# Two attentions of a two-layer network: first weights loaded a stage earlier, and a fixed bank table with deeper look-ahead

## Chip, cores, metric

One NeuronCore of a Trainium2 chip. The metric is the device time of one execution in microseconds (us). The program is written by hand: every engine (TensorE, VectorE, ScalarE, GpSimd, and SyncE, which issues transfers) has its own instruction list in order, and semaphores tie them together. A stage is a block of such lists. Between stages all engines meet at a barrier and the stage's semaphores are cleared.

## What is computed

Two layers, each: layer norm with scale and shift from a condition vector, attention, gated residual, norm, feed-forward, gated residual. Batch 2, 512 tokens, width 512. Layer 0 has 32 query heads of 128 over 8 key heads and an expert feed-forward; layer 1 has 32 heads of 16 and a mixture of low-rank experts.

```python
mod = (_silu(c) @ wmod).reshape(2, 6, 1, -1)
sa, ca, ga, sb, cb, gb = (mod[:, i] for i in range(6))
h = _layernorm(x) * (1 + ca) + sa
x = x + ga * attn(h)            # causal softmax attention, q and k rotated
h = _layernorm(x) * (1 + cb) + sb
x = x + gb * ffn(h)
```

Matrix products that need fp32 accuracy are three products of split operands, high x high, high x low and low x high (lines 99 to 101). To split a weight, ScalarE copies it rounded (high) and GpSimd subtracts (low).

## The kernel before

**First stage** (from line 1970). SyncE loads the condition vector, half of x, the eight chunks of the first two modulation pieces, the other half of x and then the 16 chunks of the last four pieces (256 KB each). VectorE computes the norm's statistics (L275 to L292) and the low parts of the norm's output (L301), and between them the first modulation rows and columns (L176, L185, L186). At its end it does the second modulation rows, the gates (L191 to L196) and the second columns. TensorE does the products (L157), small turns (L169) and the norm's transposes (L337); ScalarE roots (L307), scale and shift (L321) and high parts (L345). SyncE waits for the gates, stores them to HBM (L1996) and waits until the store has landed, since the gates' buffer goes with the stage. `Norm.act` issues the roots first where `roots_first` is set, and else each root ahead of its batch.

**First attention** (`layer0_attention`). Its weights come through a ring `raw` of four buffers in 256 KB chunks (L531), after the table of rotations (L525). Chunk c waits until chunk c-4 is split. ScalarE makes the high part (L660), GpSimd the low part (L544). The first projection waits for the first split, and VectorE's first rotation (L731, L733) for the table. The output is accumulated in `g.y`.

**Second attention** (`layer1_attention`). It runs over 16 groups of four heads. For a group n:
- Q and K are turned by TensorE (L1514) and copied by ScalarE to `q_t` (L1600) and `k_t` (L1606).
- S: scores query by key in three parts, S0, S1, S2 (L1525). VectorE masks them and takes each row's maximum into `g.q1` (L1645).
- M: q with the maxima in a spare column is turned and copied (L1612).
- T: flipped scores, key by query, less the maximum, in three parts (L1536). ScalarE takes exponentials (L1593, exp0 to exp2 below), GpSimd clears the future part of the diagonal blocks (L1679).
- V0 to V3: products with the values by key tile (L1546), in the order 0, 1, 3, 2. ScalarE copies the sum (L1618); BACK turns it (L1555); VectorE divides (L1653, L1658).

The loop's round p has S of group p+1, M and T of p, V0, V1, V3 of p, V2 and BACK of p-1, and Q and K of p+2. PSUM has eight banks. One is fixed for the value sum, the other seven are given out in turn in the order of `SEQUENCE`, so a fill takes the bank that was given out seven places before, and waits until it was read.

```python
RING, out_bank = 7, g.bank[7]
SEQUENCE = (("S", 1, 0), ("M", 0, 0), ("T", 0, 0), ("S", 1, 1), ("T", 0, 1), ("BACK", -1, 0), ("Q", 2, 0),
            ("K", 2, 0), ("S", 1, 2), ("T", 0, 2))
```

`emptied_at` tells the count of which semaphore says that a fill's bank has been read, and `free_at` collects these for each fill. A fill of S or T takes four banks, one for each head.

Of the kernel before, what the change touches and what calls it, by code (L numbers as in the profile page):

```python
# [21 lines left out]
P = 128  # L22
# [199 lines left out]
class Norm:  # L222
# [209 lines left out]
def layer0_attention(nc, g, chunks, wv_chunks, rope, rows_in):  # L432
    with ExitStack() as ctx:
# [3 lines left out]
        RAW = 4  # L437
        raw = sb("raw", [P, RAW, 512])
        wq = [sb(f"wq_{p}", [P, REP, KT, HD0], F32R) for p in ("hi", "lo")]
        wk = [sb(f"wk_{p}", [P, KT, HD0], F32R) for p in ("hi", "lo")]  # L440
        wv = [sb(f"wv_{p}", [P, KT, 2 * HD0], F32R) for p in ("hi", "lo")]
# [10 lines left out]
        table = sb("table", [P, 2, T])  # L452
# [6 lines left out]

        raw_in = [sem(f"raw_in{r}") for r in range(RAW)]  # L460
        table_in = sem("table_in")
        noughts = sem("noughts")
        names = ("raw_hi", "split", "scores", "maxed", "exped", "rsummed", "normed", "turned_mm", "pt_hi_done",
                 "pt_done", "pv", "o_hi_done", "o_done", "out_mm", "proj_mm", "rotated", "roped",
                 "qk_hi_done", "qk_done", "v_mm", "v_hi_done")
        s_ = {n: sem(n) for n in names}
# [4 lines left out]
        weights = weight_order(first, rest)  # L471
        MM = ("PROJ", "V", "OUT")
# [44 lines left out]
        def with_weights(pieces):  # L517
            items = [(at, 1, part, op) for at, part, op in pieces] + [(at, 0, "split", w) for at, w in weights]
            return [x[2:] for x in sorted(items, key=lambda x: x[:2])]
# [204 lines left out]
        def _(dve):  # L724
# [64 lines left out]
            dve.wait_ge(table_in, 16)  # L789
# [646 lines left out]
def layer1_attention(nc, g):  # L1436
# [3 lines left out]
    with ExitStack() as ctx:  # L1440
# [23 lines left out]
        RING, out_bank = 7, g.bank[7]  # L1464
        SEQUENCE = (("S", 1, 0), ("M", 0, 0), ("T", 0, 0), ("S", 1, 1), ("T", 0, 1), ("BACK", -1, 0), ("Q", 2, 0),
                    ("K", 2, 0), ("S", 1, 2), ("T", 0, 2))

        def emptied_at(kind, n, part, i):
# [6 lines left out]
            return {"M": "m_taken", "BACK": "normed", "Q": "q_taken", "K": "k_taken"}[kind], n + 1  # L1475

        bank_of, free_at, user, place = {}, {}, {}, 0
        for p in range(-2, FOURS + 1):
# [12 lines left out]
        def bank(kind, n, part=0, i=0):  # L1491
            return bank_of[kind, n, part, i]
# [698 lines left out]
```

## Time and profile before

| | us |
|---|---|
| median of 3 runs (lowest, highest) | 1615.0 (1613.07, 1621.01) |
| the profiled execution | 1612.5 |
| its span | 1610.8 |
| TensorE busy | 1359.8 (84%) |
| VectorE busy | 876.7 (54%) |
| ScalarE busy | 793.9 (49%) |
| GpSimd busy | 496.7 (31%) |

The span is from the first to the last instruction; some 1.7 us of the execution lie around it. "PE" in a row is a matmul, "PEld" a weight load, DVE VectorE, ACT ScalarE, POOL GpSimd, SPq SyncE's queue. The mean granted clock of TensorE is 0.947 of full.

### The profile page before, as it was taken

The page shows a single profiled execution, that of the slowest core. Times are in us where ns is not written, and L with a number is a line of the kernel's source. Part 1 is how long each engine was busy: PE and PEld are TensorE (multiplying, and loading weights), DVE is VectorE, ACT ScalarE, POOL GpSimd, SP SyncE. Part 2 cuts the span into 40 slices and gives each one's busy share as a digit, 9 for nine tenths or more (in the row PEclk, how much of TensorE's full clock was granted, in tenths as well). Part 3 has the DMA queues.
Part 4 walks back from the last instruction along what each step waited for, and adds up shares of the span by engine and source line. Part 5 has one row for each costly group of instructions (what it writes and reads, how often), then busy time and mean ns, then how long its engine had stood idle before and what let it go on. Part 6 is the DMA issues. An engine that isn't in the chain of part 4 may idle for free. (4 is left out here: it accounts for less than half of the span.)

```text
span 1610.8 us, 22459 instructions
## 1 busy us (share of the span) xinstructions
PE 1359.8 (84%) x7516; PEld 1009.5 (63%) x7516; DVE 876.7 (54%) x2379; ACT 793.9 (49%) x1794; POOL 496.7 (31%) x488
## 2 busy tenths in 40 slices
PE   3799999999999999999975999995199777777588
PEld 1578788887888778887763736662177333333466
DVE  5566666666666666676655521113733655553444
ACT  3376766767667666676662312321241555554131
POOL 0652532534334343342300041124182111112340
PEclk9899999999999999999998799998599999998889
DMA  6210100101001010034003645544200000000201
GB/s 214 87 53 14 46 14 8 53 14 47 14 8 53 14 47 14 14 118 139 1 1 132 257 150 173 180 135 153 98 1 1 2 1 1 1 1 27 72 7 46
DMA packets 51955, 97.03 MB, mean 60 GB/s; under 512 B 7261, under 2 KB 15725, under 8 KB 51843
## 3 DMA queue, kind: packets, MB, share of 16 engines
q1 hardware_dynamic: 46003, 78.76, 14.7%
q0 software_dynamic: 5120, 16.78, 2.9%
q8 instruction: 62, 1.02, 0.3%
q14 instruction: 50, 0.41, 0.1%
q10 hardware_dynamic: 720, 0.06, 0.0%
HBM read 72.51 MB, written 23.08 MB: 59 GB/s over the span
## 5 line engine op out<-in xcount | busy, mean ns | idle before, releaser
L551 POOL TENSOR_TENSOR a_turned<-a_by_cos,a_by_sin 128x512 f32<-128x512 f32 x80 | 102.9, 1286 | 407.3 <-DVE a_by_sin L733 407.3
L691 ACT ACTIVATE a_probs<-a_probs,a_negmax 128x128 f32<-128x128 f32 (+3 forms) x256 | 143.1, 559 | 124.4 <-DVE a_negmax L750 123.1
L1645 DVE CUSTOM_DVE_ANT_0 banks<-banks,shade 128x128 f32<-128x128 f32 (+3 forms) x256 | 117.2, 527 | 86.0 <-PE banks L1525 86.0
L750 DVE CUSTOM_DVE_ANT_0 a_probs<-banks,shade 128x128 f32<-128x128 f32 (+3 forms) x256 | 124.6, 487 | 71.3 <-PE banks L101 67.9
L699 ACT ACTIVATE a_probs<-a_probs,a_rsum 128x128 f32<-128x128 f32 (+3 forms) x256 | 140.8, 550 | 0.0
L766 DVE TENSOR_TENSOR a_pt_lo<-banks,a_pt_hi 128x512 fp32r<-128x512 f32 x160 | 105.3, 682 | 35.0 <-ACT a_pt_hi L706 34.5
L1593 ACT ACTIVATE a_probs<-banks 128x512 f32<-128x512 f32 (+1 forms) x192 | 85.5, 532 | 73.7 <-PE banks L1536 73.7
L733 DVE TENSOR_TENSOR a_by_sin<-a_plain,a_table 64x512 f32<-64x512 f32 x160 | 119.1, 745 | 2.2
L99 PE MATMUL banks<-a_wo_hi,a_o_hi 128*128 128x512 f32 x256 | 106.8, 417 | 15.0 <-issue 15.0
L557 POOL TENSOR_TENSOR a_qk_lo<-a_turned,a_qk_hi 128x512 fp32r<-128x512 f32 x80 | 105.4, 1321 | 25.1 <-ACT a_qk_hi L676 25.1
L760 DVE RECIPROCAL a_rsum<-a_rowsum 128x1 f32<-128x1 f32 x256 | 42.0, 164 | 121.2 <-ACT a_probs L691 118.0
L1679 POOL TENSOR_SCALAR_AFFINE_SELECT a_probs<-a_probs 128x512 f32<-128x512 f32 x64 | 39.8, 634 | 210.7 <-ACT a_probs L1593 210.7
L626 PE MATMUL banks<-ident,a_probs 128*128 128x128 f32 x640 | 90.1, 276 | 14.9 <-ACT a_probs L699 14.9
L99 PE MATMUL banks<-h_hi_attention,a_wq_hi 128*128 128x512 f32 x256 | 102.1, 399 | 0.0
L101 PE MATMUL banks<-a_wo_hi,a_o_lo 128*128 128x512 f32 x256 | 101.3, 396 | 0.0
L100 PE MATMUL banks<-a_wo_lo,a_o_hi 128*128 128x512 f32 x256 | 101.1, 395 | 0.0
L101 PE MATMUL banks<-h_hi_attention,a_wq_lo 128*128 128x512 f32 x256 | 101.1, 395 | 0.0
L100 PE MATMUL banks<-h_lo_attention,a_wq_hi 128*128 128x512 f32 x256 | 101.0, 395 | 0.0
L706 ACT ACTIVATE a_pt_hi<-banks 128x512 fp32r<-128x512 f32 x160 | 89.0, 582 | 9.5 <-PE banks L626 9.5
L731 DVE TENSOR_TENSOR a_by_cos<-a_plain,a_table 128x512 f32<-128x512 f32 x80 | 67.1, 839 | 46.3 <-ACT a_plain L667 40.6
L626 PEld LDWEIGHTS banks<-ident,a_probs 128*128 128x128 f32 x640 | 73.3, 141 | 25.7 <-ACT a_probs L699 18.9
L99 PE MATMUL banks<-a_qk_hi 128*128 128x128 f32 (+3 forms) x256 | 80.7, 315 | 4.5 <-POOL a_qk_lo L557 4.5
(316 smaller groups left out, 3361.5 us busy)
## 6 DMA issues: line engine op xcount, KB each, us to landing
a_raw<-in_chunks SPq DMA_DIRECT2D x72, 256.0 KB, 2.7
rows_in<-a_nought SPq DMA_DIRECT2D x64, 128.0 KB, 1.9
w<-in_w SPq DMA_DIRECT2D x16, 512.0 KB, 8.3
xs<-rows_in SPq DMA_DIRECT2D x32, 256.0 KB, 2.6
rows_out<-e_prod POOLq DMA_DIRECT2D x32, 256.0 KB, 2.7
wmod_first<-in_wmod SPq DMA_DIRECT2D x24, 256.0 KB, 7.0
w<-in_w SPq DMA_DIRECT2D x16, 256.0 KB, 9.4
k<-in_l_chunks SPq DMA_DIRECT2D x16, 256.0 KB, 5.0
```

Source lines behind the costliest of these rows:

```text
L99: pe.matmul(out, lh, rh, start=start, stop=False)
L100: pe.matmul(out, lh, rl, start=False, stop=False)
L101: return pe.matmul(out, ll, rh, start=False, stop=stop)
L551: pool.tensor_tensor(turned[:, n % 2, :], by_cos[:, :], by_sin[:, :], ALU.add).then_inc(s_["roped"], 1)
L557: pool.tensor_tensor(qk[1][:, s % 2, x, :], turned[:, n % 2, :], qk[0][:, s % 2, x, :].bitcast(F32), ALU.subtract).then_inc(s_["qk_done"], 1)
L626: mm = pe.transpose(turn_banks[n % 2][:, h * P:(h + 1) * P], probs[:, unit_of(s, u) % 2, h, j * P:(j + 1) * P], g.ident[:, :])
L691: act.activation(p_, p_, ACT.Exp, scale=-1.0, bias=negmax[:, n % ring:n % ring + 1], accum_out=rowsum[:, n % ring:n % ring + 1]).then_inc( ...
L699: act.activation(p_, p_, ACT.Copy, scale=rsum[:, n % ring:n % ring + 1]).then_inc(s_["normed"], 1)
L733: last = dve.tensor_tensor(by_sin[z:z + half, :], plain[a:a + half, n % 2, :], table[a:a + half, 1, :], ALU.mult)
L750: dve.tensor_tensor_reduce(out=probs[:, unit % 2, h, 0:w], in0=score_banks[n % 3][:, 0:w], in1=g.shade[:, TT * P - w:], scale=-1.0, scalar ...
L766: dve.tensor_tensor(pt[1][:, n % 2, :], turn_banks[n % 2][:, :], pt[0][:, n % 2, :].bitcast(F32), ALU.subtract).then_inc(s_["pt_done"], 1)
L1645: dve.tensor_tensor_reduce(out=unmasked, in0=unmasked, in1=g.shade[:, TT * P - w:], scale=-1.0, scalar=-NEG, op0=ALU.add, op1=ALU.min, acc ...
```

## The change

First stage and first attention:
- A new class `FirstWeights` holds the weight ring, the split weights of K, Q and V and the rotation table. It is made ahead of the first stage and lives through the attention.
- SyncE loads the ring's four chunks and the table in the first stage, between the second half of x and the last 16 modulation chunks.
- ScalarE makes the high parts of the first two chunks (K and the first Q) at the end of its list there, GpSimd the low parts. The attention's lists begin with the third chunk, and SyncE's with the fifth.
- The gates lie in a corner of `g.y`. SyncE issues their store and doesn't wait for it. VectorE waits for it ahead of its first rotation, and the next norm stage's SyncE ahead of reading the gates back.
- A second group of semaphores is cleared after the attention.
- `Norm.act` issues the first batch's root ahead of its wait for the modulation, in every case. In its callers the order of instructions is what it was.

Second attention: a table `BANKS` says which banks each kind of fill uses, in every group, with all eight in use. The round p has S of group p+2, K of p+3, Q of p+4, M and T of p+1, V0, V3, V1 of p, V2 and BACK of p-1; before, no fill was more than two groups ahead. The order of each engine's list follows.

```diff
     def act(self, act, roots_first=False):
         g = self.g
+        self.act_root(act, 0)
         if roots_first:
-            for b in range(B):
-                self.act_root(act, b)
+            self.act_root(act, 1)
         if self.mod_ready is not None:
             act.wait_ge(*self.mod_ready)
         for b in range(B):
-            if not roots_first:
+            if b and not roots_first:
                 self.act_root(act, b)
...
+class FirstWeights:
...
+    RAW, SPLIT = 4, 2
...
+    def load(self, sync):
+        for c in range(self.RAW):
+            sync.dma_start(self.raw[:, c, :], self.srcs[c]).then_inc(self.raw_in[c], 16)
+        sync.dma_start(self.table[:, :, :], self.rope).then_inc(self.table_in, 16)
...
+    def high(self, act, c):
+        hi, _, src = self.views(c)
+        act.wait_ge(self.raw_in[c], 16)
+        act.activation(hi, src, ACT.Copy).then_inc(self.raw_hi, 1)
+
+    def low(self, pool, c):
+        hi, lo, src = self.views(c)
+        pool.wait_ge(self.raw_hi, c + 1)
+        pool.tensor_tensor(lo, src, hi.bitcast(F32), ALU.subtract).then_inc(self.split, 1)
...
-            sync.dma_start(table[:, :, :], rope).then_inc(table_in, 16)
             for c, (_, (what, which, of)) in enumerate(weights):
-                if c >= RAW:
-                    sync.wait_ge(s_["split"], c - RAW + 1)
+                if c < RAW:
+                    continue
+                sync.wait_ge(s_["split"], c - RAW + 1)
...
-            dve.wait_ge(table_in, 16)
+            dve.wait_ge(begun.table_in, 16)
+            dve.wait_ge(g.stored, 16)
...
-        RING, out_bank = 7, g.bank[7]
-        SEQUENCE = (("S", 1, 0), ("M", 0, 0), ("T", 0, 0), ("S", 1, 1), ("T", 0, 1), ("BACK", -1, 0), ("Q", 2, 0),
-                    ("K", 2, 0), ("S", 1, 2), ("T", 0, 2))
+        BANKS = {("S", 0): (7, 3, 4, 6), ("S", 1): (7, 0, 1, 3), ("S", 2): (5, 7, 6, 4),
+                 ("T", 0): (2, 4, 6, 5), ("T", 1): (1, 2, 0, 3), ("T", 2): (3, 1, 5, 0),
+                 ("M", 0): (5,), ("BACK", 0): (7,), ("Q", 0): (1,), ("K", 0): (0,), ("V", 0): (2,)}
+        SEQUENCE = (("S", 2, 0), ("K", 3, 0), ("M", 1, 0), ("S", 2, 1), ("T", 1, 0), ("BACK", -1, 0), ("T", 1, 1),
+                    ("S", 2, 2), ("Q", 4, 0), ("V", 0, 0), ("T", 1, 2))
+        PERIODS = range(-4, FOURS + 1)
...
+            for p in PERIODS:
+                scored, turned = 0 <= p + 2 < FOURS, 0 <= p + 1 < FOURS
+                if scored:
+                    score(p + 2, 0)
+                if 0 <= p + 3 < FOURS:
+                    turn(g.k1, p + 3, "K", "k_turned")
+                if 0 <= p - 1:
                     values(p - 1, 2, True)
+                if turned:
+                    pe.wait_ge(s_["maxed"], emptied_at("S", p + 1, 2, HG - 1)[1])
+                    turn(g.q1, p + 1, "M", "m_turned")
+                if scored:
+                    score(p + 2, 1)
+                if turned:
+                    flipped(p + 1, 0)
+                if 0 <= p - 1:
                     back(p - 1)
+                if turned:
+                    flipped(p + 1, 1)
+                if scored:
+                    score(p + 2, 2)
+                if p + 4 < FOURS:
+                    turn(g.q1, p + 4, "Q", "q_turned")
+                if 0 <= p < FOURS:
                     values(p, 0, False)
+                    values(p, 3, False)
+                if turned:
+                    flipped(p + 1, 2)
+                if 0 <= p < FOURS:
                     values(p, 1, False)
...
+            for p in PERIODS:
+                turned = 0 <= p + 1 < FOURS
+                if 0 <= p + 3 < FOURS:
+                    take_k(p + 3)
+                if 0 <= p - 1:
                     take_out(p - 1)
+                if turned:
+                    take_m(p + 1)
+                    exponential(p + 1, 0)
+                    exponential(p + 1, 1)
+                if p + 4 < FOURS:
+                    take_q(p + 4)
+                if turned:
+                    exponential(p + 1, 2)
...
             def _(sync):
                 ...
                 norm.load(sync, range(TT, NT))
+                begun.load(sync)
...
-                sync.dma_start(a["gate0"], gate[0:B, :, :]).then_inc(stored, 16)
-                sync.wait_ge(stored, 16)
+                sync.dma_start(a["gate0"], gate).then_inc(g.stored, 16)
...
+                pool.wait_ge(norm.normed, NT)
+                for c in range(begun.SPLIT):
+                    begun.low(pool, c)
...
                 norm.act(act, roots_first=True)
+                for c in range(begun.SPLIT):
+                    begun.high(act, c)
```

VectorE's list in the second attention has, in round p, the maxima of S0 and S1 of group p+2, the division of p-1 and the maxima of S2 of p+2; before, the same with p+1.

## Rows read from the trace of the kernel before

**Rows 1.** Busy time by stretch (count), TensorE's clock, DMA share, GB/s.
```profile
100.00:200.00 100.00, 93.11 (x486) 78.49 (x485) 66.00 (x167) 67.66 (x160) 42.21 (x34) 1.00 0.10 30
...
1336.40:1350.50 14.10, 10.68 (x113) 5.12 (x113) 8.19 (x34) 7.52 (x16) 2.46 (x5) 1.00 0.01 1
```

**Rows 2.** Second attention, first and last instructions; start, length, and M's copies.
```profile
1242.18 0.64 PE L1514 MATMUL banks<-ident,q 128*128 128x128 f32 x4 [1.69 <-PEq L86]
...
L1612 ACT ACTIVATE a_q_m<-banks x16: 597/597/597, 1254.0 to 1463.1; 128x512 f32<-128x512 f32 x16
...
1472.04 0.64 PE L1546 MATMUL banks<-a_probs,v 128*32 128x256 f32 x8 [0.66 <-POOL a_probs L1679]
...
1475.69 1.94 PE L1715 MATMUL banks<-ident,y 128*128 128x128 f32 x8 [1.57 <-PEq L86]
```

**Rows 3.** Order of time, one group: start, length, instruction, idle time before it.
```profile
1336.37 0.94 PE L1525 MATMUL banks<-a_k_t,a_q_t 32*128 32x128 f32 x16 [0.34 <-ACT a_probs L1593]
...
1338.89 1.14 PE L1536 MATMUL banks<-a_q_m,a_k_t 32*128 32x512 f32 x8 [0.99 <-DVE q L1645]
...
1339.85 0.15 DVE L1645 DVE_READ_ACCUMULATOR2_ANT q<- 128x1 f32 x1
...
1340.14 2.06 ACT L1593 ACTIVATE a_probs<-banks 128x512 f32<-128x512 f32 x4 [1.61 <-PE banks L1536]
...
1340.88 0.93 PE L1525 MATMUL banks<-a_k_t,a_q_t 32*128 32x384 f32 x8 [0.29 <-ACT a_probs L1593]
...
1342.64 1.15 PE L1536 MATMUL banks<-a_q_m,a_k_t 32*128 32x384 f32 x16 [0.83 <-DVE q L1645]
...
1343.90 0.14 DVE L1645 DVE_READ_ACCUMULATOR2_ANT q<- 128x1 f32 x1
...
1346.33 1.14 PE L1525 MATMUL banks<-a_k_t,a_q_t 32*128 32x512 f32 x8
...
1348.44 0.71 PE L1536 MATMUL banks<-a_q_m,a_k_t 32*128 32x256 f32 x8 [0.97 <-DVE q L1645]
...
1349.21 1.21 ACT L1593 ACTIVATE a_probs<-banks 128x256 f32<-128x256 f32 x4 [2.13 <-PE banks L1536]
...
1350.10 0.14 DVE L1645 DVE_READ_ACCUMULATOR2_ANT q<- 128x1 f32 x1
...
1350.50 0.94 PE L1525 MATMUL banks<-a_k_t,a_q_t 32*128 32x128 f32 x16 [0.34 <-ACT a_probs L1593]
```

**Rows 4.** Busy time by stretch, first stage; the last two columns are DMA's.
```profile
5.00:25.00 20.00, 9.70 (x48) 4.67 (x48) 13.11 (x40) 3.87 (x8) 0.00 (x0) 1.00 1.03 378
25.00:30.00 5.00, 4.29 (x36) 1.55 (x36) 2.93 (x5) 5.00 (x10) 0.00 (x0) 1.00 0.02 7
```

**Rows 5.** Order of time, end of the first stage and start of the attention.
```profile
26.13 3.64 PE L157 MATMUL banks<-wmod_first,m_silu_c 128*32 128x512 f32 x32
...
31.88 0.69 DVE L176 COPY m_row<-banks 128x512 f32<-128x512 f32 x1
...
35.64 0.31 SPq L1996 DMA_DIRECT2D gate_scratch<-gate_first  x1
...
35.85 0.17 DVE L186 TENSOR_SCALAR mod<-banks 128x8 f32<-128x8 f32 x1
...
38.23 0.35 SPq L525 DMA_DIRECT2D a_table<-in_rope  x1
...
46.07 0.80 PE L99 MATMUL banks<-h_hi_attention,a_wk_hi 128*128 128x512 f32 x1 [12.99 <-POOL a_wk_lo L544]
```

**Rows 6.** Order of time, the first two rotations on VectorE.
```profile
52.74 1.32 DVE L731 TENSOR_TENSOR a_by_cos<-a_plain,a_table 128x512 f32<-128x512 f32 x1 [16.73 <-ACT a_plain L667]
...
56.95 0.69 DVE L731 TENSOR_TENSOR a_by_cos<-a_plain,a_table 128x512 f32<-128x512 f32 x1 [1.48 <-POOL a_turned L551]
```

**Rows 7.** Closings of stages: SP's drain at 37.4; barriers of two closings in a row.
```profile
L86 SPq DRAIN  x1: 7/7/7, 37.4 to 37.4; - x1
...
L86 SPq EVENT_SEMAPHORE  x2: 17/17/17, 1135.9 to 1136.4; - x2
```

More of the change, by code:

```diff
@@ L436, in layer0_attention @@
         sem = lambda n: g.sem(f"a0_{n}")
[L437 to L441, printed above, removed]
+        RAW = begun.RAW
+        raw, wq, wk, wv, table = begun.raw, begun.wq, begun.wk, begun.wv, begun.table
         wo = [sb(f"wo_{p}", [P, REP, D], F32R) for p in ("hi", "lo")]
@@ L471, in layer0_attention @@
         weights = weight_order(first, rest)
+        assert tuple(w for _, w in weights[:RAW]) == begun.ORDER
         MM = ("PROJ", "V", "OUT")
@@ L517, in with_weights @@
         def with_weights(pieces):
-            items = [(at, 1, part, op) for at, part, op in pieces] + [(at, 0, "split", w) for at, w in weights]
+            items = [(at, 1, part, op) for at, part, op in pieces] + [(at, 0, "split", w) for at, w in weights[begun.SPLIT:]]
             return [x[2:] for x in sorted(items, key=lambda x: x[:2])]
@@ L1474, in emptied_at @@
                 return "exped", (n * len(T_PARTS) + part) * HG + i + 1
-            return {"M": "m_taken", "BACK": "normed", "Q": "q_taken", "K": "k_taken"}[kind], n + 1
-        bank_of, free_at, user, place = {}, {}, {}, 0
-        for p in range(-2, FOURS + 1):
+            return {"M": "m_taken", "BACK": "normed", "Q": "q_taken", "K": "k_taken", "V": "out_t"}[kind], n + 1
+        free_at, user = {}, {}
+        for p in PERIODS:
             for kind, ahead, part in SEQUENCE:
@@ L1482, in layer1_attention, with bank @@
                     free_at[fill] = {}
-                    for i in range(HG if kind in "ST" else 1):
-                        bank_of[(*fill, i)] = place % RING
-                        if place % RING in user:
-                            name, count = emptied_at(*user[place % RING])
+                    for i, own in enumerate(BANKS[kind, part]):
+                        if own in user:
+                            name, count = emptied_at(*user[own])
                             free_at[fill][name] = max(count, free_at[fill].get(name, 0))
-                        user[place % RING] = (*fill, i)
-                        place += 1
-        def bank(kind, n, part=0, i=0):
-            return bank_of[kind, n, part, i]
+                        user[own] = (*fill, i)
+        def bank(kind, part=0, i=0):
+            return BANKS[kind, part][i]
         def rows(i):
@@ L1524, in score @@
                     for i in range(HG):
-                        mm = pe.matmul(g.wide[:, bank("S", n, part, i), S_COL[u]:S_COL[u] + (u + 1) * P],
+                        mm = pe.matmul(g.wide[:, bank("S", part, i), S_COL[u]:S_COL[u] + (u + 1) * P],
                                        q_t[rows(i), n % 2, u * P:(u + 1) * P],
@@ L1535, in flipped @@
                     for i in range(HG):
-                        mm = pe.matmul(g.wide[:, bank("T", n, part, i), T_COL[j]:T_COL[j] + T - j * P],
+                        mm = pe.matmul(g.wide[:, bank("T", part, i), T_COL[j]:T_COL[j] + T - j * P],
                                        k_t[rows(i), n % 3, j * P:(j + 1) * P],
@@ L1554, in back @@
                 for t in range(TT):
[L1555 removed]
+                    mm = pe.transpose(g.wide[:, bank("BACK"), t * P:(t + 1) * P], out_t[:, t, :], g.ident[:, :])
                 mm.then_inc(s_["back"], 1)
[L1558 to L1582 removed]
@@ L1650, in finish @@
             def finish(n):
-                out = g.bank[bank("BACK", n)].rearrange("p (t h d) -> p t h d", t=TT, h=HG)
+                out = g.bank[bank("BACK")].rearrange("p (t h d) -> p t h d", t=TT, h=HG)
                 dve.wait_ge(s_["back"], n + 1)
@@ L1660, in finish @@
                    .then_inc(s_["normed"], 1)
-            for p in range(-2, FOURS + 1):
-                nxt, old = 0 <= p + 1 < FOURS, 0 <= p - 1
-                if nxt:
-                    maxima(p + 1, 0)
-                    maxima(p + 1, 1)
-                if old:
+            for p in PERIODS:
+                scored = 0 <= p + 2 < FOURS
+                if scored:
+                    maxima(p + 2, 0)
+                    maxima(p + 2, 1)
+                if 0 <= p - 1:
                     finish(p - 1)
-                if nxt:
-                    maxima(p + 1, 2)
+                if scored:
+                    maxima(p + 2, 2)
         @block.gpsimd
@@ L1967, in build @@
         g.ready = ctx.enter_context(nc.semaphore("ready"))
-        g.cleared = ctx.enter_context(nc.semaphore("cleared"))
+        g.cleared, g.stored = (ctx.enter_context(nc.semaphore(n)) for n in ("cleared", "stored"))
         part = ctx.enter_context(ExitStack())
         operands(part, "attention0")
+        g.sem = semaphores(nc, part)
+        begun = FirstWeights(nc, part, g, a["chunks"], a["wv_chunks"], a["rope"])
         with ExitStack() as ph:
```

89 lines of the change are left out of this document (33 added, 56 removed).

## The prediction, made blind

> **What bounds the kernel now.** I read the busy time by stretch first. In the first attention TensorE is busy 93.1 of 100 us at full clock, while VectorE and ScalarE have a third of their time left [rows 1]. Microseconds saved before it are therefore kept behind it. In one head group of the second attention (14.1 us) TensorE is busy 10.7, VectorE 8.2, ScalarE 7.5 and GpSimd 2.5 us: no engine is full, so waits set the time [rows 1]. That stage runs from 1242.18 to 1475.69, 233.5 us [rows 2].
>
> The order of time of one group shows these waits [rows 3]. S0, S1, S2 are the three score parts, T0, T1, T2 the flipped ones, M, K, Q, BACK the turns and V0 to V3 the value products. TensorE sits idle 0.34 before S0, 0.99 before T0, 0.29 before S1, 0.83 before T1 and 0.97 before T2: 3.42 us of 14.13 (S0 to S0). T0 stands right behind M, and the copy of M (0.60) has to lie between. T1 stands right behind S1, so it waits for VectorE's first maximum there and for all of exp0. T2 stands right behind S2 and waits for its first maximum. Those are waits between neighbours in one queue, which a different order can fill.
>
> At the start, DMA is full from 5 to 25 us at 378 GB/s and empty behind it [rows 4]. The second modulation product starts at 26.13, VectorE takes its rows at 31.88 because it was busy until then, and ends at 36.02 [rows 5]. The store of the gates is issued at 35.64 and the stage waits for it, so the next opens at 38.23. There the table and the first weights are only loaded, copied and split: the first projection starts at 46.07, 7.84 us later [rows 5].
>
> **First stage.** What it removes: behind the opening, the load of 0.5 MB of table and of the chunks, the copy and the split. All the first projection asks for is now ready. What it adds:
> - DMA: 4 chunks of 256 KB and 512 KB of table, 1.57 MB, are queued ahead of the 16 last modulation chunks. At 378 GB/s [rows 4] that is 4.2 us, so the last lands near 29.3 instead of 25.1. SP's five more issues hide behind the full DMA engines. The first eight modulation chunks and all of x are queued ahead of them, and the norm is not touched. The second product then starts at 29.3, not 26.13, and its 32 matmuls (3.64, [rows 5]) last to 33.0. Bounds: 0 late, if the engines take them beside each other, and 5.
> - ScalarE: two copies of 0.6 behind the norm's last, with nothing waiting for it. GpSimd: two splits of some 1.3 (an estimate from the rotation in [rows 6], which ran beside one) from about 31.9 to 34.4; GpSimd is idle there. TensorE waits for neither.
> - VectorE takes the rows at 33.0 instead of 31.88 and ends 4.14 later, as before, at 37.2, plus up to twice 0.63 for the splits beside it; I take 0.3: 37.5.
> - The wait for the store goes. From VectorE's end to an opening without such a wait I take 0.85, which is what lay between SP's drain behind the store at 37.4 [rows 7] and 38.23. The bound is 0.8 to 1.0. VectorE of the next stage gets the wait in its place, ahead of its first rotation. That one starts 6.7 us behind the first matmul (52.74 against 46.07), the store lands 2 us behind its issue: covered.
>
> So the first projection starts at 37.5 + 0.85 = 38.3, against 46.07: 7.7 us saved (bounds 6.5 and 9.2). Behind it come the third and fourth chunk (already in the ring) and then three more, whose loads start with the stage; GpSimd splits five instead of seven ahead of the first rotation. The projection from cold clock takes about 5 us in both, so I expect no new wait. One semaphore group more is cleared behind the attention. Where two such closings stand in a row, their barriers pass at 1135.9 and 1136.4, so one more costs 0.5 [rows 7]. **Net: 7.2 us.** The reordering in the norm's ScalarE part changes no order in any caller: the first stage still does both roots first, and the others have no modulation wait there. I cost it at nothing.
>
> A row on the port: a rotation's product took 1.32 beside a GpSimd split and 0.69 without one [rows 6]. The Trainium skill says why (SBUF — State Buffer, "SBUF: two separate sides"): a VectorE instruction with two SBUF operands and a GpSimd instruction that reads SBUF exclude each other for a whole instruction. By that rule the gate chain would stand still for the rest of one split and the stage would end 0.7 later instead of 0.3; that speaks against the splits there, for 0.4 us of the sum.
>
> **Second attention.** The same instructions run; only bank, order and look-ahead change. I lay out one group from the start of S0 as 0, with lengths from [rows 3]. TensorE's are those of its rows less 0.07 of pipeline, which the next part overlaps: S0 and S1 0.87, T0, T1 and S2 1.07, T2 0.65. The turns (0.5 each) and V2 0.55, V0 1.0, V3 0.25, V1 0.75 are my split of what these leave of its 10.35 without waits. The others: from a part's first matmul to its last maximum 3.63 for S0, 3.16 for S1 and 3.91 for S2; the exponentials 2.07, 2.07 and 1.21; 0.11 for a handover.
> - S0 0 to 0.87, K, V2 and M behind it to 2.43. S1 needs the first two of four heads' maxima of S0 (bank 7 and 3) and the copy of K: 2.50. Its idle time is 0.07.
> - T0 needs all maxima of S0 (banks 4 and 6): 3.63 + 0.11 = 3.74. M's copy is done at 3.2 behind those of K and of the output on ScalarE. Idle 0.38. T0 ends at 4.88, exp0 runs 4.99 to 7.06.
> - BACK follows at 4.81. T1 needs all maxima of S1: VectorE starts these at 3.50 and needs 2.17 (3.16 less 0.99 of matmuls and handover), so 5.67 + 0.12 = 5.79. Idle 0.39. exp1 runs 7.05 to 9.12.
> - S2 needs all of exp0 (bank 5) and BACK's output taken (6.4): 7.17. Idle 0.30. Its maxima are done at 11.07.
> - Q, V0, V3 fill TensorE to 9.98. T2 needs all of exp1 (9.23) and Q's copy (9.70): no wait. V1 ends at 11.38. exp2 runs 10.8 to 12.0; K of the next group asks for it at 12.25.
> - The next S0 asks for all maxima of S2 (11.19) and the first of exp2 (11.26). It starts at 11.38.
>
> So one group takes **11.4 us** instead of 14.13, with 1.1 of idle time instead of 3.4. It is an unstable figure: the loop S0, T0, exp0, S2, maxima, S0 has 11.19, just 0.2 below TensorE's own chain. Any handover longer than 0.11 in it comes out in full. The bounds are TensorE without a wait, 14.13 - 3.42 - five pipeline tails of 0.07 = 10.35, and the order before, 14.13.
>
> Ends of the stage: one more group is in flight. Group 1's S0 waits for all maxima of group 0, which follow one another on VectorE: opening to the first S0 1.9, then 3.63, 2.17 and 2.70, so 10.5 us. Before, M's first copy was at 11.8 [rows 2]; now T0 comes at 14.2. Then fifteen groups have scores in them: 11.2, 11.3 and thirteen of 11.38, to 181.0. In the last, without scores, T0 comes at 1.9, exp1 ends at 7.2, V1 of the last but one at 8.95, then V2, its copy and BACK to 10.9, three value parts of the last to 12.95, then V2 and what follows it, 3.65 as before (1472.04 to 1475.69, [rows 2]): 16.6. Together 10.5 + 170.5 + 16.6 = 197.6, against 233.5: **35.9 us.**
>
> **Sum.** 35.9 + 7.2 = 43.1. The profiled execution takes 1612.5, so 1569.4; the median, 1615.0, is 2.5 above it: **1572.**
>
> **Rivals.**
> 1. The loop through both engines is longer than I made it: six handovers with 0.2 more each, or a VectorE part held up by PSUM turns. Group 12.4, 15 groups, so 15 us more: 1587. For it: 0.2 of slack. Against it: the same handovers show 0.1 in [rows 3].
> 2. TensorE closes its gaps (group 10.4): 15 us less, 1557. It would need S2 not to wait for exp0.
> 3. Two of the old waits come back in another place, for instance ScalarE, whose queue has the copies of K, output and M ahead of exp0, comes late to T0: group 13.5, 1572 + 31 = 1603.
> 4. **Slower than before:** the fixed table chains everything. If S1 waited for all of S0's maxima, T1 for S1's, and so on, a group would be S0 3.74 + S1 3.27 + T1 and exp1 3.4 + T2 and exp2 2.1 + S2 4.03 = 16.5 us, 1572 + 15 x 5.1 = 1649. It decides above 14.25 us a group (11.38 + 43.1 / 15). Against it: S1 asks for two of four heads, and exp1 lies beside S2.
>
> That the first stage gives nothing (weights late) would add 7 to each.
>
> **Chances.** Forecast 0.62 (own range 1563 to 1580: group 11.1 to 11.8, first stage 5.5 to 9), rival 1 0.20, rival 2 0.10, rival 3 0.05, rival 4 0.03. The range runs from 1560, where TensorE closes most gaps, to 1588, where rival 1 lies. About 0.5% (8 us) is what a measurement of this kernel can tell from no change: faster by more than that 0.95, within 0.02, slower 0.03.
>
> **What would show it.** The first projection at 38.3; the second modulation product at 29.3; a stage opening about 0.9 behind VectorE's last; the second attention 198 us long with S0 every 11.4 us; idle time of 0.3 to 0.4 before T0, T1 and S2, none before T2. Wrong would be: T2 idle (then exp1 or Q's copy is late), S0 waiting for VectorE (rival 1), a clock below full in the second attention, where it is 1.00 now [rows 1].

## The result, with the profile after

The changed kernel takes 1576.7 us (median, 1576.2 to 1578.0), against 1614.4 for the kernel before, measured again beside it: ratio 0.976, 95% interval 0.973 to 0.979. That is 37.6 us less, where 43 were forecast. The profiled executions are 1612.5 before and 1578.0 after, with spans of 1610.8 and 1576.2. One execution of a later run, with the first part alone, ran at a granted clock of 0.82 throughout and took 1698.9 us; it is left out of that run's numbers. The next paragraphs divide the 34.6 us of span.

**First stage.** By stretch (busy time and count of PE, PEld, DVE, ACT, POOL, then TensorE's granted clock, DMA share, GB/s), the kernel after:

```profile
5.00:25.00 20.00, 9.03 (x48) 4.57 (x48) 13.20 (x40) 3.93 (x8) 0.00 (x0) 1.00 1.05 387
25.00:30.00 5.00, 0.66 (x4) 0.42 (x4) 2.93 (x5) 5.00 (x10) 0.00 (x0) 0.92 0.80 295
30.00:35.00 5.00, 4.94 (x24) 1.35 (x28) 1.40 (x3) 2.12 (x5) 2.50 (x2) 0.50 0.00 0
```

And in order of time (start, length, instruction, idle time before it):

```profile
30.06 6.58 PE L157 MATMUL banks<-wmod_first,m_silu_c 128*32 128x512 f32 x32 [4.05 <-DMA wmod_first<-in_wmod]
...
36.70 0.69 DVE L176 COPY m_row<-banks 128x512 f32<-128x512 f32 x1 [4.81 <-PE banks L157]
...
40.68 0.17 DVE L186 TENSOR_SCALAR mod<-banks 128x8 f32<-128x8 f32 x1
...
42.15 0.77 PE L99 MATMUL banks<-h_hi_attention,a_wk_hi 128*128 128x512 f32 x1 [4.24 <-PEq L86]
```

The transfer now runs on between 25 and 30 us at 295 GB/s, where it was at 7 [rows 4]. TensorE sits idle for 4.05 us until the last modulation chunk lands; its granted clock is 0.92 on average between 25 and 30 us and 0.50 (1.2 GHz) between 30 and 35, and the same 32 matmuls take 6.58 us instead of 3.64 [rows 5]. VectorE now waits 4.81 us for them. The first projection starts at 42.15 instead of 46.07: 3.9 saved. The copy and the first weights are indeed out of the way: no GpSimd wait stands ahead of it any more.

**Between the attentions.** The 3.9 shrink. The first attention's last add stands at 865.16 instead of 868.76 (3.6 kept). Behind it come the two copies of gate rows; the rows of after, then of before, on VectorE:

```profile
865.16 0.69 DVE L817 TENSOR_TENSOR y<-banks,y 128x512 f32<-128x512 f32 x1 [3.10 <-PE banks L101]
870.65 0.69 DVE L219 COPY rows_out<-banks 128x512 f32<-128x512 f32 x1 [4.79 <-PE banks L213]
872.35 0.69 DVE L219 COPY rows_out<-banks 128x512 f32<-128x512 f32 x1 [1.01 <-PE banks L213]
```

```profile
868.76 0.69 DVE L783 TENSOR_TENSOR y<-banks,y 128x512 f32<-128x512 f32 x1 [3.12 <-PE banks L101]
873.03 0.69 DVE L219 COPY rows_out<-banks 128x512 f32<-128x512 f32 x1 [3.58 <-PE banks L213]
873.93 0.69 DVE L219 COPY rows_out<-banks 128x512 f32<-128x512 f32 x1 [0.21 <-PE banks L213]
```

From the add to the second copy it is 7.19 us after and 5.17 before: 2.0 of the 3.6 are gone. The second closing is 0.4 of that: SyncE issues the gates' load 1.96 us behind the add instead of 1.59. The other 1.6 is the clock: the four products of the gate rows now take 3.63 us instead of 2.02, at a granted clock of 0.50 from 869 us on, and the copies stand 1.7 apart instead of 0.9. The second attention opens at 1240.42 instead of 1242.18 [rows 2]: 1.8 us of the first part are left.

**Second attention.** One group after, whole: TensorE in order of time, with the stretch of that group below it.

```profile
1331.96 0.94 PE L1561 MATMUL banks<-a_k_t,a_q_t 32*128 32x128 f32 x16
1332.83 0.66 PE L1550 MATMUL banks<-ident,k 128*128 128x128 f32 x4
1333.41 0.64 PE L1582 MATMUL banks<-a_probs,v 128*32 128x256 f32 x8
1333.98 0.66 PE L1550 MATMUL banks<-ident,q 128*128 128x128 f32 x4
1334.57 0.93 PE L1561 MATMUL banks<-a_k_t,a_q_t 32*128 32x384 f32 x8
1335.85 1.14 PE L1572 MATMUL banks<-a_q_m,a_k_t 32*128 32x512 f32 x8 [0.35 <-DVE q L1684]
1336.92 0.66 PE L1591 MATMUL banks<-ident,a_out_t 128*128 128x128 f32 x4
1337.85 1.15 PE L1572 MATMUL banks<-a_q_m,a_k_t 32*128 32x384 f32 x16 [0.27 <-DVE q L1684]
1339.23 1.14 PE L1561 MATMUL banks<-a_k_t,a_q_t 32*128 32x512 f32 x8 [0.23 <-ACT a_probs L1632]
1340.30 0.66 PE L1550 MATMUL banks<-ident,q 128*128 128x128 f32 x4
1340.89 1.28 PE L1582 MATMUL banks<-a_probs,v 128*32 128x512 f32 x16
1342.10 0.71 PE L1572 MATMUL banks<-a_q_m,a_k_t 32*128 32x256 f32 x8
1342.75 0.85 PE L1582 MATMUL banks<-a_probs,v 128*32 128x384 f32 x8
1343.53 0.94 PE L1561 MATMUL banks<-a_k_t,a_q_t 32*128 32x128 f32 x16
```

```profile
1331.96:1343.53 11.57, 10.72 (x117) 5.04 (x113) 8.04 (x34) 7.48 (x18) 2.49 (x4) 1.00 0.01 1
```

The group takes 11.57 us instead of 14.13 [rows 3]. TensorE works as long as before (10.72, against 10.68 in [rows 1]); what went is idle time: 0.35 before T0, 0.27 before T1, 0.23 before S2, nothing before S0, S1 and T2, 0.85 in all instead of 3.42.

The rounds that open the stage are another matter. The first line is of before, the others of after:

```profile
1242.00:1254.60 12.60, 6.70 (x68) 3.93 (x68) 8.77 (x43) 2.78 (x6) 0.00 (x0) 1.00 0.00 0
```

```profile
1249.00:1252.00 3.00, 1.24 (x16) 0.65 (x16) 1.62 (x6) 0.00 (x0) 0.00 (x0) 0.86 0.00 0
1252.00:1255.00 3.00, 3.00 (x24) 2.24 (x23) 2.63 (x16) 1.54 (x3) 0.00 (x0) 0.57 0.00 0
```

The second group's S0 now comes behind 2.50 us of idle TensorE, and the granted clock falls to 0.57 of full between 1252 and 1255 us; before, the longest idle time in these rounds is 1.39 and the clock stays at 1.00. All twelve profiled executions with the new second attention show such a fall in the first 32 us of the stage, and the two with the old one do not. What sets it off no run isolates: the longest single wait there is 1.0 to 2.5 us, depending on the execution, so its length alone does not part the two. Here the stage is hardly longer for it. In the same kernel run again the clock averages 0.73 over 25 us, and the stage takes 201.7 us.

The stage's ends:

```profile
1240.42 0.63 PE L1550 MATMUL banks<-ident,q 128*128 128x128 f32 x4 [1.69 <-PEq L86]
...
1440.15 1.07 PE L1754 MATMUL banks<-ident,y 128*128 128x128 f32 x8 [1.58 <-PEq L86]
```

It is 199.7 us long instead of 233.5 [rows 2]: 33.8 saved. From there to the end it takes 136.05 instead of 135.1; here TensorE waits once, for 1.90, for GpSimd's split of the output weights. Over all runs this stretch took 132.3 to 136.1 us, so I don't count the 0.9 as an effect of the change. So the span's 34.6 are 1.8 + 33.8 - 0.9, to rounding. The medians say 3 more than the profiled executions do, as these lay 1.9 below one median and 1.3 above the other.

From the page after, the busy shares of the whole span:

```profile
PE 1361.2 (86%) x7516; PEld 1009.2 (64%) x7516; DVE 875.2 (56%) x2379; ACT 792.8 (50%) x1794; POOL 497.0 (32%) x488
```

### The profile page after: what moved, and what is told of

The parts are those of the page before. It is cut to its first block and busy times, and to the rows that moved or that the text cites. A ratio compares the mean times of both kernels' runs of the same rounds, so it can differ in the third digit from the quotient of the medians.

```text
span 1576.2 us, 22483 instructions
## 1 busy us (share of the span) xinstructions
PE 1361.2 (86%) x7516; PEld 1009.2 (64%) x7516; DVE 875.2 (56%) x2379; ACT 792.8 (50%) x1794; POOL 497.0 (32%) x488
## 5 line engine op out<-in xcount | busy, mean ns | idle before, releaser
L99 PE MATMUL banks<-a_pt_hi,a_v_hi 128*128 128x512 f32 x160 | 67.9, 424 | 19.5 <-DVE a_pt_lo L800 19.4
```

Of the source, the lines that this page charges most:

```text
L99: pe.matmul(out, lh, rh, start=start, stop=False)
```

## The experiments

The theory after the result: the second attention's gain is that of the new order and table, and TensorE's own chain now sets its group; the first part fell short because its DMA wait lets the clock fall. Ratios are to the kernel before, run beside each on the same chip.

**The two parts alone.** First, the kernel before with the second attention's function of the changed kernel:

```diff
-        RING, out_bank = 7, g.bank[7]
 ...
+        BANKS = {("S", 0): (7, 3, 4, 6), ("S", 1): (7, 0, 1, 3), ("S", 2): (5, 7, 6, 4),
 ...
```

> The changed kernel with the first stage and first attention of before; only the second attention is new. The traces of before and after differ by 33.8 us in that stage (233.5 against 199.7), the rest is an offset of the first part. If the parts add up as the traces say (the first part brings 3.9 us at the first projection, but 1.8 at the opening of the second attention), this takes about 1580 us, 33 to 36 below before. By the prediction's price of the first part (7.2 us) it would take 1584.

Measured: 1581.3 us, ratio 0.977 (0.974 to 0.980). The first projection starts at 45.74, near the 46.07 of before. This part alone brings nearly all.

Then the changed kernel with the old function of the second attention:

```diff
-        BANKS = {("S", 0): (7, 3, 4, 6), ("S", 1): (7, 0, 1, 3), ("S", 2): (5, 7, 6, 4),
 ...
+        RING, out_bank = 7, g.bank[7]
 ...
```

> The changed kernel with the second attention of before; only the first stage and first attention are new. As the traces read: first projection at 42.2, opening of the second attention 1.8 us earlier than before, time about 1612, hardly to be told from before. By the prediction (7.2 us) 1607.

Measured: 1609.1 us, ratio 0.996 (0.994 to 0.999). That lies between the two values expected and decides for neither. The product again:

```profile
30.39 5.09 PE L157 MATMUL banks<-wmod_first,m_silu_c 128*32 128x512 f32 x32 [4.05 <-DMA wmod_first<-in_wmod]
...
41.00 0.77 PE L99 MATMUL banks<-h_hi_attention,a_wk_hi 128*128 128x512 f32 x1 [4.24 <-PEq L86]
```

The wait is the same, the product 5.09 instead of 6.58: the granted clock is 0.50 between 30 and 32 us here and back at 1.00 from 34. The two ratios multiply to 0.973, and the changed kernel measured 0.976 (and 0.973 and 0.975 in later runs): within the noise the parts add up.

**Weights behind the modulation.** Ring and table are loaded behind the last modulation chunk:

```diff
-                begun.load(sync)
 ...
                         mod.load(sync, n, k)
+                begun.load(sync)
```

> The changed kernel with the ring and table loaded behind the last modulation chunk instead of ahead of the last 16. Theory: the 1.57 MB ahead make the second modulation product wait 4 us, TensorE's clock falls to half while it waits, and the product takes 6.6 instead of 3.6 us. Then here the product starts near 26.1 at full clock, VectorE takes the rows at 31.9, the opening comes near 37.4 and the first projection at 37.4 instead of 42.2: 4 to 5 us less, about 1572. Rival (the weights are what is late): chunks land only by 28 to 29 and the splits, at 31 to 34, would be late: no gain, 1577.

Measured: 1572.4 us, ratio 0.972 (0.969 to 0.974). The product starts at 26.82 and takes 3.64, the old length. But the chain behind it shows something new:

```profile
32.44 1.27 POOL L467 TENSOR_TENSOR a_wk_lo<-a_raw,a_wk_hi 128x512 fp32r<-128x512 f32 x1 [29.73 <-ACT a_wk_hi L462]
32.49 0.68 DVE L176 COPY m_row<-banks 128x512 f32<-128x512 f32 x1
33.21 0.78 DVE L191 TENSOR_SCALAR m_row<-m_row 64x512 f32<-64x512 f32 x1
...
33.66 1.45 POOL L467 TENSOR_TENSOR a_wq_lo<-a_raw,a_wq_hi 128x512 fp32r<-128x512 f32 x1
34.02 1.63 DVE L192 SCALAR_TENSOR_TENSOR m_row<-m_row 64x512 f32<-64x512 f32 x1
35.69 0.42 DVE L193 TENSOR_SCALAR m_row<-m_row 64x512 f32<-64x512 f32 x1
...
39.24 0.76 PE L99 MATMUL banks<-h_hi_attention,a_wk_hi 128*128 128x512 f32 x1 [5.55 <-PEq L86]
```

Beside GpSimd's two splits the gate steps take 0.78 and 1.63; in the changed kernel, whose splits end before them at 34.3, they take 0.42 and 0.68. That is 1.3 us on the chain, all of it from the overlap; the first projection, expected at 37.4, stands at 39.24 for this and for rows taken 0.6 later than expected. The Trainium skill (SBUF — State Buffer, "SBUF: two separate sides") says that a VectorE instruction in a two-port performance mode and a GpSimd instruction lock each other out of a shared pair of ports, and that one with two SBUF inputs does so with a GpSimd instruction that reads SBUF. The trace agrees: L192, with two SBUF inputs, takes 0.95 longer, where 1.09 of the split is still to run at its start, and the copy out of PSUM beside the first split keeps its 0.68. Even so, the first projection is 2.9 earlier than in the changed kernel's first profiled execution, and 1.6 earlier than in its next one (40.83).

**The same with one split at the start**, the other left to the attention's own list:

```diff
-                for c in range(begun.SPLIT):
-                    begun.low(pool, c)
+                begun.low(pool, 0)
```

> Ring and table loaded behind the last modulation chunk as in e3_ring_last, and of the two GpSimd splits only the first stays in the first stage; the second opens GpSimd's list in the attention. In e3_ring_last the gate steps L191 and L192 took 0.78 and 1.63 beside the splits instead of 0.42 and 0.68. Theory: without the second split L192 is back at 0.7, VectorE ends 0.95 earlier, and the first projection comes near 38.2 instead of 39.2, 4 us ahead of the changed kernel; the second split is needed only 5 us behind the first matmul and is hidden. Ratio to before 0.971 or a little less. Rival: the second projection waits for the split, nothing gained on e3.

Measured: 1575.8 us, ratio 0.973 (0.970 to 0.975). L192 takes 0.68 again, and the first projection is as early as it was in no other run, but the next gap is larger:

```profile
37.31 0.76 PE L99 MATMUL banks<-h_hi_attention,a_wk_hi 128*128 128x512 f32 x1 [4.38 <-PEq L86]
...
52.17 0.39 PE L99 MATMUL banks<-a_wv_hi,h_hi_attention 128*128 128x256 f32 x1 [2.57 <-DVE a_v_lo L774]
```

This second product on V's weights stands 14.86 us behind the first projection. In the changed kernel's three profiled executions that is 13.26, 13.26 and 13.15, whether TensorE waits 0.57 or 1.84 in front of it, and with the ring last 12.97, so TensorE does not set it. The deferred split (1.29) stands ahead of the other splits in GpSimd's list, which is the likely cause; no run isolates it. Against the changed kernel on the same chip, of 3.5 us at the first projection 1.9 are left at this product (54.09 there) and 1.0 at the attention's last add.

**The clock of the second product**, by 32 useless transposes that fill the wait:

```diff
                 norm.pe(pe)
+                for f in range(32):
+                    pe.transpose(g.bank[4][:, ...], norm.xn[:, f % NT, 0:P], g.ident[:, :])
                 mod.pe_rows(pe, 1)
```

> The changed kernel with 32 transposes of no use (their bank is read by nobody) between the norm's transposes and the second modulation product, so that TensorE is not idle while the last modulation chunks arrive. Theory (the clock that fell in the pause made the product take 6.6 us instead of 3.6): the clock stays full until the product, it takes 3.6 again from its start near 30.1, VectorE has the rows near 34 instead of 36.7, and the first projection comes about 2.5 us earlier (39.5), less what the GpSimd splits cost VectorE, beside which the gate steps now run. Rival (the product is slow since its last chunks still arrive): 6.6 us again, first projection at 42.

Measured: 1574.0 us, ratio 0.972 (0.969 to 0.974).

```profile
30.09 3.64 PE L157 MATMUL banks<-wmod_first,m_silu_c 128*32 128x512 f32 x32 [0.53 <-DMA wmod_first<-in_wmod]
...
39.24 0.77 PE L99 MATMUL banks<-h_hi_attention,a_wk_hi 128*128 128x512 f32 x1 [4.25 <-PEq L86]
```

The chunk lands as late as before, the granted clock stays at 1.00 up to and through the product, and the product is back at 3.64. The clock made the difference, and not chunks that were still arriving. The changed kernel itself, on this chip:

> The changed kernel as it is, as the measure for the runs beside it: about 1577, ratio 0.976.

Measured: 1576.2 us, ratio 0.973 (0.971 to 0.975). Product 30.27, 5.04 long; first projection 40.83, so 1.6 later than with the transposes, of which 0.9 is left at the attention's last add (864.13 against 863.21). The medians are 2.2 apart, and the intervals of their ratios overlap: the trace decides here, not the time.

**One closing instead of two.** I took the gate rows' half clock for a result of the second closing. The early semaphores are cleared with the attention's own, with one barrier less:

```diff
-def semaphores(nc, scope):
-    taken = []
+def semaphores(nc, scope, more=()):
+    taken = list(more)
 ...
-        g.sem = semaphores(nc, ctx)
+        g.sem = semaphores(nc, ctx, begun.sems)
```

> The changed kernel with the early semaphores cleared in the closing of the first attention, so that only one barrier stands behind it instead of two. The prediction's price: 0.4 to 0.5 us. Theory from the trace of after: the longer pause also lets TensorE's clock fall at 868.9, ahead of the four gate products (before it fell at 873.7, behind them), which costs 1.6 us more. Then 2 us less, 1574.7, and the second of the gate rows' copies follows the first by 0.9 us instead of 1.7.

Measured: 1577.3 us, ratio 0.975 (0.972 to 0.977). The price held: the gates' load is issued 1.59 us behind the add, as before, so 0.4 is won there, which the whole time can't show. The theory of the clock fell: the copies stand at 870.46 and 872.16, still 1.7 apart. Across the profiled executions it goes either way. With one closing the copies are 0.9 apart in the kernel before, and 1.7 with the second attention alone and in this run. With two they are 1.0 in three executions (the first part alone, the changed kernel run a second time, the ring last) and 1.7 in six, the changed kernel's first and third among them.

**Is it the idle time, then?** The transposes of before, and 14 more while TensorE waits for the gate's DMA:

```diff
+                for f in range(14):
+                    pe.transpose(g.bank[5][:, ...], g.ident[:, :], g.ident[:, :])
                 pe.wait_ge(gate_in, 16)
                 rows.pe(pe)
```

> The changed kernel with 32 useless transposes ahead of the second modulation product (as in the run with these alone) and 14 more at the head of TensorE's stream in the stage behind the first attention, while it waits for the gate's DMA. Theory, the gate rows' slow form is the clock that falls over that wait: their two copies 0.9 us apart and the first product 0.6 us, not 1.1, in every run; against the kernel with the first transposes alone 1.6 us less, about 1572.5. Rival, the clock there depends on something else than TensorE's idleness: copies 1.7 apart as before, no gain.

Measured: 1577.1 us (1569.8 to 1580.4), ratio 0.975 (0.973 to 0.978). On VectorE:

```profile
860.91 0.69 DVE L817 TENSOR_TENSOR y<-banks,y 128x512 f32<-128x512 f32 x1 [3.14 <-PE banks L101]
865.72 0.69 DVE L219 COPY rows_out<-banks 128x512 f32<-128x512 f32 x1 [4.12 <-PE banks L213]
866.58 0.69 DVE L219 COPY rows_out<-banks 128x512 f32<-128x512 f32 x1 [0.17 <-PE banks L213]
```

From the add to the second copy it takes 5.67 us, against 7.19, 5.84 and 7.41 in the changed kernel's three executions, with 0.9 between the copies, and the granted clock stays at 1.00 through the four products. That is what the theory says. It is not proven by it: two runs have these transposes, and of the twelve profiled executions without them four had the near copies too. The whole time does not show the 1.5 us: the runs of this one kernel lie 10 us apart, and the expected 1572.5 was missed.

**What sets the group in the second attention.** Q is turned twice, right behind S2:

```diff
                 if p + 4 < FOURS:
+                    emptied("Q", p + 4)
+                    for t in range(TT):
+                        pe.transpose(g.wide[:, bank("Q"), ...], g.q1[:, tile(p + 4, t), ...], g.ident[:, :])
                     turn(g.q1, p + 4, "Q", "q_turned")
```

> The changed kernel with each group's q turned twice into the same bank (four more 128x128 transposes a group, in the place of the first four). Theory, TensorE's own chain sets the group of the second attention: the turn's length comes back in full, group 11.57 -> about 12.0 to 12.2 us, q's copy and all of S0 to S2 as far apart as before, whole kernel +7 to +9 us. Rival, the loop of maxima, exponentials and turns sets it and TensorE's sum only fits in: the turn stands between S2's products and T2's, where T2 doesn't wait, so the waits before S0 to T1 shrink by as much and the group stays within 0.1 us, whole kernel +2 us at most.

Measured: 1581.3 us, ratio 0.977 (0.974 to 0.980).

```profile
1328.17 1.14 PE L1572 MATMUL banks<-a_q_m,a_k_t 32*128 32x512 f32 x8 [0.36 <-DVE q L1688]
...
1332.62 0.66 PE L1618 MATMUL banks<-ident,q 128*128 128x128 f32 x4
1333.11 0.60 PE L1550 MATMUL banks<-ident,q 128*128 128x128 f32 x4
...
1340.18 1.14 PE L1572 MATMUL banks<-a_q_m,a_k_t 32*128 32x512 f32 x8 [0.36 <-DVE q L1688]
```

T0 comes every 12.01 us instead of 11.57: the added work comes back in full, and the idle times (0.36, 0.27, 0.23) stay. The rival, by which the loop of maxima and exponentials leaves room for it, falls. Behind S2, then, TensorE's own queue leads to the next S0. Ahead of S2 it does not: T0 waits for S0's maxima and S2 for exp0, so the first 7.27 of the 11.57 us run through VectorE and ScalarE, and less work on TensorE there would only make its waits longer. The last sentence is read from the rows; no run tried it. The stage takes 206.0 us (1241.29 to 1447.28), against 199.8 in the changed kernel beside it: 6.2 more, near the 6.6 that fifteen groups make. The whole is 2.9 longer by the medians, less than the 7 to 9 expected; the time alone would not have decided it.

**Table or order.** The new order, but its eight banks given out in turn from a ring of seven, with one for the value products:

```diff
-        BANKS = {...}
+        RING, out_bank = 7, 7
 ...
+                    for i in range(HG if kind in "ST" else 1):
+                        bank_of[(*fill, i)] = place % RING
```

> The changed kernel with the new order and look-ahead, but with the banks given out as before: seven in turn and one fixed for the value sum. Laid out by hand with the same lengths: S1 has to wait for three of four heads' maxima (3.1), T0 for the first maximum of S1 (4.8), T1 for the second of exp0 (7.2), S2 for the first of exp1 (9.2), the next S0 for S2's maxima (13.2) and TensorE behind T2 (13.6): a group of about 13.4 instead of 11.6, about 27 us more than the changed kernel. Rival (look-ahead does it, the table is incidental): 11.6 to 12, at most 5 us more.

Measured: 1607.6 us, ratio 0.992 (0.989 to 0.995).

```profile
1316.87 0.93 PE L1561 MATMUL banks<-a_k_t,a_q_t 32*128 32x384 f32 x8 [0.47 <-DVE q L1684]
1318.58 1.14 PE L1572 MATMUL banks<-a_q_m,a_k_t 32*128 32x512 f32 x8 [0.78 <-issue]
...
1321.07 1.15 PE L1572 MATMUL banks<-a_q_m,a_k_t 32*128 32x384 f32 x16 [0.76 <-ACT a_probs L1632]
1322.92 1.14 PE L1561 MATMUL banks<-a_k_t,a_q_t 32*128 32x512 f32 x8 [0.71 <-ACT a_probs L1632]
```

The group is 13.50 us, 13.4 was expected. Idle time stands again before S1 (0.47), T0, T1 and S2 (0.7 to 0.8 each). In a settled group, order and look-ahead alone save 0.6 of 14.13; the table, which puts each part on the banks that come free first, saves the next 1.9.

The whole stage shows less than that. Here it is 233.1 us long, hardly less than the 233.5 of before, since its opening ran at half clock:

```profile
1258.00:1282.00 24.00, 18.75 (x108) 8.52 (x100) 8.25 (x36) 11.26 (x23) 3.18 (x6) 0.50 0.00 1
```

Two groups take 16.06 and 18.26 us there. This was one of the two slowest of six executions, which lie between 1599.0 and 1613.2.

**The best version,** from the runs above: ring and table last, and the 14 transposes ahead of the gate rows, with the changed kernel, unedited, beside it on the same chip.

```diff
-                begun.load(sync)
 ...
                         mod.load(sync, n, k)
+                begun.load(sync)
 ...
+                for f in range(14):
+                    pe.transpose(g.bank[5][:, ...], g.ident[:, :], g.ident[:, :])
                 pe.wait_ge(gate_in, 16)
```

> Ring and table loaded behind the last modulation chunk, and 14 useless transposes while TensorE waits for the gate's DMA behind the first attention. If the gains of both places stand: first projection at 39.2, gate rows 0.9 us apart, 3 to 5 us less than the changed kernel, 1571 to 1573, the fastest of the study. If the start's gain is lost in the first attention as with the late split: within 1.5 us of the changed kernel.

> The changed kernel itself, beside the three others on this chip: 1574 to 1578. The second modulation product at half clock for part or all of its length (5.0 to 6.6 us), the group of the second attention 11.57 us.

Measured: 1571.6 us (1569.7 to 1574.8), ratio 0.971 (0.969 to 0.974), and for the changed kernel 1578.4 us (1574.5 to 1580.4), ratio 0.975 (0.973 to 0.978). The first projection stands at 38.75 and 41.13, the gate rows' copies 0.85 and 1.71 apart. The new version is faster than both kernels by its median, 6.8 us below the changed kernel; the two intervals overlap a little. Ring last alone had 1572.4, so what the transposes add to it can't be told apart. The clock still takes some back: in the new version's profiled execution the second attention is 201.9 us long, against 199.8, at a clock of 0.74 over 25 us of its opening, against 0.93.

## Why the prediction was right or wrong

The time came out 4.7 us above the 1572 forecast, within the forecast's own range. The waits that each part was to remove did go; what the first part costs was mis-sized, above all by the clock, and the group of the second attention a little. The sign of being wrong "a clock below full in the second attention" did come, in the stage's opening rounds.

- **The second modulation product's length, "its 32 matmuls (3.64) last to 33.0": the step that failed.** It started at 30.06, not 29.3, and took 6.58 in the profiled execution, 5.0 to 6.5 in others. I carried the length over from a row at full clock and did not ask what the idle time in front of it does to the clock; with that time filled it is 3.64 again. The Trainium skill (TensorE: Matmul & The Clock Gate, "HAM oscillation — how this bites in real kernels") tells the same of a matmul kernel that waits for DMA between its products and starts the next one at the low clock; the trace agrees, with 6.58 against 3.64. That is 2.9 of the 3.8 us missing at the first projection, and the late start is 0.8 more: the last bytes move between 29.0 and 29.5 us, near the 29.3 forecast, and TensorE goes on only at 30.06. The opening's price was off as well: SP's drain came at 41.3, 0.45 behind VectorE's end, and the first projection 0.85 behind the drain, so 1.3 stood in place of 0.85. The 0.3 for the splits, which was not paid, nearly makes up for it.
- **"Net: 7.2", the first part kept behind the attention.** The attention itself kept 3.6 of 3.9, as forecast. The closing behind it was priced by its barriers, 0.5, and measured 0.4. What the price left out is what follows: the gate rows' four products run at either clock level from execution to execution, which the row of the closings could not show. 1.8 us arrived at the second attention in the first pair of profiled executions and 4.1 in that of the first part alone (1238.07 against 1242.18). By the medians the first part alone had 7.8 (1616.9 to 1609.1; 2.3 to 9.9 by its interval). How much of the 7.2 is there stays open within that. In the profiled pair 8.5 of the whole 43.1 are missing, by the medians 5.5: that the time came so near is in part the scatter of executions.
- **The group, 11.38: mis-sized, 11.57.** The fifteen of them, up to M's last turn, took 173.7 us instead of 170.5. From S0 to S2 it took 7.27 instead of 7.17: the handover from S0's last maximum to T0 was 0.26, not 0.11, and four exponentials took 2.02 (eight in a row 4.03), not 2.07. From S2 to the next S0 it took 4.30 instead of 4.21, by Q's turn of 0.59 from start to start in place of 0.5. The other turns were 0.58 to 0.59 as well, but in front of a wait that costs nothing. In the old order Q's and K's turns stood side by side, 0.49 from start to start; alone between other products a turn takes longer. TensorE's own work from start to start was thus 10.51 us, above the 10.35 that the prediction held for its bound. The prediction also gives an idle time of 0.39 before T1, where its own lengths leave 0.48.
- **The waits of the layout came out, 0.1 to 0.2 us late:** S1 at 2.61 (2.50 forecast), T0 at 3.89 (3.74), T1 at 5.89 (5.79), S2 at 7.27 (7.17), T2 at 10.14 (9.98) without a wait. The rows show 0.35, 0.27 and 0.23 idle before T0, T1 and S2; with the 0.07 of pipeline that the forecast counts as idle it is 0.42, 0.34 and 0.30, where 0.38, 0.39 and 0.30 were forecast. Opening to the second group's S0 was 10.3 (10.5), in spite of the clock; from M's last turn to the end it was 15.7, where the forecast's 16.6 begins one value product earlier. The whole stage was 199.7 (197.6).
- **The rivals.** Rival 1, a longer loop, did not come: doubling Q's turn shows that the loop is not the bound. Rival 2 asked for a group of 10.4 and could not come with 10.51 of work in it. Rival 3's group of 13.5 is just what the ring of seven gives, by waits in new places, though not through ScalarE's queue alone. Rival 4 did not come.
- **The port.** In the changed kernel the splits end before the gate steps begin, since the product was late; neither 0.3 nor 0.7 was paid. With the ring last they overlap, and it is 1.3: my upper bound of twice 0.63, not the 0.3 that I took.

## What to carry to other kernels

When a load is put in front of a transfer that TensorE waits for, price the idle time twice: once as the wait, and once as the clock at which the next product runs. Look at a stage's opening rounds apart from its settled ones: here the clock fell in them in every execution with the deeper look-ahead. To forecast a rearranged loop, follow the chain through all engines and add only the work that lies on it: here four turns were each 0.08 to 0.09 too short in the forecast, and only the one behind the last wait counted. Give a shared buffer by a table laid out from the order in which parts come free, not in turn: the same order of instructions took 13.5 us in one and 11.6 in the other.

## What the runs showed of the hardware

- After 4.05 us of waiting for a DMA, the same 32 matmuls took 5.04, 5.09, 5.25, 5.46, 6.48 or 6.58 us in six executions, at a granted clock of 0.50 at first, in place of 3.64 at 1.00; with transposes in the wait they took 3.64, in both runs that had them.
- The products of the gate rows, behind a closing and a DMA wait of 3.1 to 3.8 us, ran at either level without any change to them: the copies behind them 0.9 to 1.0 us apart in four executions, 1.7 in eight. In this kernel that is some 1.6 us of scatter from a single place.
- In the opening of the new second attention, with single waits of TensorE of 1.0 to 2.5 us at most, the granted clock fell below full in all twelve executions; in the old one, with 1.4 at most, in neither of two. Where its code was the changed kernel's, the stage took 199.7 to 201.9 us.
- VectorE's gate steps beside a GpSimd split: L192 1.63 us against 0.68, L191 0.77 or 0.78 against 0.42 (in all three runs where a split lay beside it), the copy out of PSUM 0.68 to 0.69 in either case.
